# W_dec regrouped on chip, a new early memory layout, block 6's FFN in the experts' banks, two gate groups for blocks 1 to 7

## The diff under test

`Wp`, a copy of W_dec with k outermost, is made on the chip by DVE (the even groups of four k) and ACT (the odd ones), and PE's 30 matmuls read it. Six matmul calls on a constant tile ahead of them are left out. The early buffers are laid out anew: `Wp` shares its memory with the staging of h1 and h2, whose loads wait until U is done; other loads change their queue or place. The gates form three groups, (0,1), (1,4), (4,8), in place of four. ACT takes the scaling of the mixing weights from DVE. Block 6's FFN runs as a tail job "r" whole in banks 0 to 2, with memory of its own in the experts' buffers (mGs) where the others use G; block 7's halves "p" and "q" follow, p in FB behind block 5, q in banks 0 to 2 behind block 6. The lists of all engines are reordered; only PE's of block 7 is shown.

```diff
-    GROUPS = ((0, 1), (1, 2), (2, 5), (5, 8))
+    GROUPS = ((0, 1), (1, 4), (4, 8))
...
+        hs = sb("hs", [P, 4096], stack=early)
+        h1s, h2s = parts(hs, 2048, 2048)
+        Wp = hs[0:MU + 1, 0:KR * (D + 1)].rearrange("m (k i) -> m k i", k=KR)
...
+        TAIL = {"r": Tail(1, slice(0, T), 0, mGs[:, 0:FC, :], bank[0:3], 0),
+                "p": Tail(0, half[0], 0, G, FB, (NB - 2) * USES),
+                "q": Tail(1, half[1], 1, mGs[:, 0:FC, :], bank[0:3], USES)}
...
-                (7, "H0 H1 ~F1 -O6 -O7 ~F2 -XT =Z ~F3 B H2 H3 =Y H4 O0 ~F4 ~F5 ~F6 ~F7 H5 H6 O1 -Tt =YT H7 ~F8 ~F9 ~F10 ~F11 H8 -Ts "
-                    "O2 H9 H10 ~F12 =F0 O3 H11 -Th =F1 -Z =F2 H12 O4 H13 =F3 H14 O5 -Y H15 =F4 =F5 =F6 =F7 O6 O7 =F8 =F9 -YT XT "
-                    "=F10 =F11 =F12 -F0 -F1 Tt -F2 Ts Th -F3 Z -F4 -F5 -F6 -F7 Y -F8 -F9 -F10 YT -F11 Fq0 -F12 Fq1 Fp0 Fq2 Fp1 Fq3 "
-                    "Fp2 Fq4 Fp3 Fq5 Fq6 Fq7 Fp4 Fp5 Fp6 Fp7 Fq8 Fq9 Fq10 Fp8 Fq11 Fp9 Fp10 Fp11 Fq12 Fp12"),
+                (7, "H0 H1 ~F1 =Ts -O6 H2 ~F2 =Th H3 -O7 H4 ~F3 =Z H5 B -XT ~F4 ~F5 ~F6 H6 ~F7 H7 =Y -Tt H8 H9 O0 -Ts ~F8 ~F9 O1 "
+                    "-Th =YT ~F10 H10 ~F11 -Z ~F12 =F0 H11 H12 O2 H13 =F1 O3 H14 -Y H15 =F2 O4 O5 =F3 -YT O6 O7 XT -Fr0 =F4 =F5 =F6 "
+                    "-Fr1 =F7 Tt -Fr2 Ts =F8 =F9 Th -Fr3 Z =F10 Y -Fr4 -Fr5 =F11 YT -Fr6 -Fr7 =F12 Fp0 -Fr8 Fp1 -Fr9 -Fr10 -Fr11 "
+                    "Fp2 Fq0 -Fr12 Fp3 Fq1 Fq2 Fp4 Fp5 Fq3 Fp6 Fp7 Fq4 Fq5 Fq6 Fq7 Fp8 Fp9 Fp10 Fp11 Fq8 Fq9 Fq10 Fq11 Fp12 Fq12"),
...
-            lx(1)
-            lx(2)
-            load(h1s[:, :], A["h1T"], ld_w[1])
-            load(h2s[:, :], A["h2T"], ld_w[2])
-            load(xTr[0][:, :], A["xT"][:, 3 * T:5 * T], ld_x[0])
             load(xTr[1][:, :], A["xT"][:, 5 * T:8 * T], ld_x[1])
+            load(W2[:, :, :].rearrange("p n d -> p (n d)"), A["W2T"], ld_w2)
             load(w3s[:, :], A["w3T"], ld_w[3])
+            sp.wait_ge(u_even, 4)
+            sp.wait_ge(u_odd, 4)
+            load(h1s, A["h1T"], ld_w[1])
+            load(h2s, A["h2T"], ld_w[2])
...
-            pe.wait_ge(warm_ready, 1)
-            for _ in range(WARM):
-                pe.matmul(bank[6][:, :], Uall[:, 0:P], Uall[:, 0:T], start=True, stop=True)
             pe.wait_ge(setup0, 1)
-            pe.wait_ge(ld_wd, 48)
-            wd = Wd[0:MU + 1, :].rearrange("m (i k) -> m k i", k=KR)
             for k in range(KR):
+                if k % 8 == 0:
+                    pe.wait_ge(wd_even, k // 8 + 1)
+                elif k % 8 == 4:
+                    pe.wait_ge(wd_odd, k // 8 + 1)
...
-                mm = pe.matmul(bank[k // 4][:, (k % 4) * B:(k % 4 + 1) * B], wd[:, k, 0:D], muT[:, :], start=True, stop=True)
+                mm = pe.matmul(bank[k // 4][:, (k % 4) * B:(k % 4 + 1) * B], Wp[:, k, 0:D], muT[:, :], start=True, stop=True)
...
-            def F_half(passes, h, b, k):
+            def F_tail(passes, j, b, k):
...
                 def free(use):
                     m = use - 3
-                    if m < 0 and h == 0:
-                        bank_free(b * USES + use)
-                    elif m < 0:
+                    if m < 0 and j is TAIL["p"]:
+                        bank_free(j.at + use)
+                    elif m < 0 and j is TAIL["r"]:
                         pe.wait_ge(x1_ready, NB)
                         pe.wait_ge(m_gelu, NB * NH)
+                    elif m < 0 and m + USES < 4 * FC:
+                        pe.wait_ge(p_g[j.s], m + USES - 2 * FC + 1)
+                    elif m < 0:
+                        pe.wait_ge(p_out[j.s], 1)
...
+            act.wait_ge(setup0, 1)
+            act.wait_ge(ld_wd, 48)
             load(earlyP[:, :], A["earlyP"], ld_small)
-            load(W2[:, :, :].rearrange("p n d -> p (n d)"), A["W2T"], ld_w2)
+            wd = Wd[0:MU + 1, :].rearrange("m (i k) -> m k i", k=KR)
+            for q in range(1, 8, 2):
+                act.activation(Wp[:, 4 * q:min(4 * q + 4, KR), :], wd[:, 4 * q:min(4 * q + 4, KR), :], ACT.Copy).then_inc(wd_odd, 1)
+            for b in (1, 2):
+                load(keep[b][:, :], A["xT"][:, b * T:(b + 1) * T], x_in[b])
+            load(xTr[0][:, :], A["xT"][:, 3 * T:5 * T], ld_x[0])
...
-            dve.memset(Uall[:, 0:T], 1.0).then_inc(warm_ready, 1)
...
+            wd = Wd[0:MU + 1, :].rearrange("m (i k) -> m k i", k=KR)
+            dve.wait_ge(ld_wd, 48)
+            for q in range(0, 8, 2):
+                dve.tensor_copy(Wp[:, 4 * q:4 * q + 4, :], wd[:, 4 * q:4 * q + 4, :]).then_inc(wd_even, 1)
```

More of the change, by code:

```diff
@@ L1 @@
+from collections import namedtuple
 from contextlib import ExitStack
@@ L17 @@
 MASKED = -3.0e38
+Tail = namedtuple("Tail", "s cols n G ring at")
 class Chain:
@@ L135, in build @@
         sa, syT = sz, sth
+        muT = sb("muT", [MU + 1, B], stack=early)
+        Vk = sb("Vk", [KR, P], stack=early)
+        onesf = sb("onesf", [2, P], stack=early)
+        pair = sb("pair", [32, BB], stack=early)
+        aw_e = sb("aw_e", [P, 6], stack=early)
+        awx = sb("awx", [P, 4], stack=early)
+        sbn = sb("sbn", [P, 3, 6], stack=early)
+        smv = sb("smv", [P, 3, 2], stack=early)
+        sve = sb("sve", [P, 3], stack=early)
+        srs = sb("srs", [P, 3], stack=early)
+        b2f = sb("b2f", [64 + 3 * E, P], stack=early)
         tab8f = sb("tab8f", [NI, P], stack=early)
@@ L173, in build @@
         early.close()
-        mG = [sb(f"mG{i}", [P, HC, T]) for i in range(NMG)]
+        mGs = sb("mG", [P, NMG * HC, T])
+        mG = [mGs[:, i * HC:(i + 1) * HC, :] for i in range(NMG)]
         gcm, gp = [None, None], [None, None]
         gcm[0] = sb("gcm0", [P, TT, 3 * P])
+        ct = sb("ct", [P, T])
         gp[0] = sb("gp0", [P, TT, 2 * P])
@@ L181, in build @@
         xh, tt, ss, hh = [norms[:, i, :, :] for i in range(4)]
-        gp[1] = sb("gp1", [P, TT, 2 * P])
-        gcm[1] = sb("gcm1", [P, TT, 3 * P])
-        ct, cs_, ch = [sb(f"c{k}", [P, T]) for k in "tsh"]
+        cs_, ch = [sb(f"c{k}", [P, T]) for k in "sh"]
         TH = sb("TH", [P, T])
@@ L260, in build, with tail_bank, tail_lo, tail_layer_done @@
         half = [slice(h * T2, (h + 1) * T2) for h in range(2)]
[L262 to L271, removed]
+        TAIL = {"r": Tail(1, slice(0, T), 0, mGs[:, 0:FC, :], bank[0:3], 0),
+                "p": Tail(0, half[0], 0, G, FB, (NB - 2) * USES),
+                "q": Tail(1, half[1], 1, mGs[:, 0:FC, :], bank[0:3], USES)}
+        def tail_bank(j, use):
+            return j.ring[(j.at + use) % 3][:, 0:j.cols.stop - j.cols.start]
+        def tail_lo(eng, j, k):
+            eng.wait_ge(p_lo[j.s], j.n * (FC + 4) + (k + 1 if k < FC else FC + (k - FC) // 2 + 1))
+        def tail_layer_done(eng, j, layer):
+            if j is TAIL["r"]:
+                eng.wait_ge(n_mm, (NB - 3) * NMM + (2 * FC, 3 * FC, NMM)[layer - 1])
+            else:
+                eng.wait_ge(p_mm[1], (2 * FC, 3 * FC, NMM)[layer - 1])
+        staged = (w12s[:, :], h1s, h2s, w3s[:, :])
         split = (w12, h1w, h2w, w3)
         def weights_done(eng, *ns):
-            eng.wait_ge(w_lo, max((1, 4, 3, 2)[n] for n in ns))
+            eng.wait_ge(w_lo, max((1, 3, 2, 4)[n] for n in ns))
         def wide(v, n):
@@ L534, in gm @@
                     pe.wait_ge(tc_lo, b + 1)
-                if b == 1:
                     pe.wait_ge(g96_ready, 1)
-                    pe.wait_ge(gd_ready, 1)
-                elif b == 2:
-                    pe.wait_ge(gd_ready, 2)
-                elif b == GROUPS[3][0]:
-                    pe.wait_ge(gd_ready, 3)
+                for g in range(1, NG):
+                    if b == GROUPS[g][0]:
+                        pe.wait_ge(gd_ready, g)
                 for t in range(TT):
@@ L587, in fold @@
                     pe.matmul(XL[:, 0:P], syT[:, n * B:(n + 1) * B], wsc[:, 2 + n, :], start=(n == 0), stop=(n == 2))
-                for n, w_ in enumerate((0, 1, 5)):
-                    mm = pe.matmul(XE[0:NI, 3 * P:4 * P], tbT[:, n, :], wsc[:, w_, :], start=(n == 0), stop=(n == 2))
+                for n, w_ in enumerate((3, 1, 2)):
+                    mm = pe.matmul(XE[0:NI, 3 * P:4 * P], tbT[:, n, :], wmix[:, w_, :], start=(n == 0), stop=(n == 2))
                 mm.then_inc(fold_mm, 1)
@@ L803, in _ @@
                 two = PASSES[0:2]
-                run(dict(steps, F=partial(F, two), Fp=partial(F_half, two, 0), Fq=partial(F_half, two, 1)), ORDER["PE"][branch:])
+                run(dict(steps, F=partial(F, two), Fr=partial(F_tail, two, TAIL["r"]), Fp=partial(F_tail, two, TAIL["p"]),
+                         Fq=partial(F_tail, two, TAIL["q"])), ORDER["PE"][branch:])
             with pe.Else():
@@ L901, in fhi @@
                 act.wait_ge(f_full, b + 1)
-                if b:
+                if b == LAST:
+                    act.wait_ge(p_mm[1], FC)
+                elif b:
                     act.wait_ge(n_mm, (b - 1) * NMM + FC)
+                else:
+                    act.wait_ge(tc_ready, NB)
```

(89 more changed lines are left out.)

132 lines of the change are left out of this document (58 added, 74 removed), and 110 rows, old and new, of the table ORDER.

## The computation

```python
def _L0_cond_ref(x, mu, W_dec, b_dec, V):            # mu 128x64, W_dec 64 x (129*30)
    U = (mu @ W_dec + b_dec).reshape(B, IN_DIM + 1, K)   # K = 30 is the inner index
    param = jnp.einsum('bik,kj->bij', U, V)
    return jnp.einsum('bsd,bde->bse', x, param[:, :-1, :]) + param[:, -1, :][:, None, :]
def _L0_ffn_ref(x, Wg, bg, W1, b1, W2, b2):          # 8 experts, hidden 256, top 2
    topk_scores, topk_idx = jax.lax.top_k(xf @ Wg.T + bg, 2)
    w = jax.nn.softmax(topk_scores, axis=-1)
    h = jax.nn.gelu(jnp.einsum('td,ehd->teh', xf, W1) + b1[None], approximate=False)
    o = jnp.einsum('teh,eoh->teo', h, W2) + b2[None]
    ...
def _L1_cond_ref(...):
    h = _ln(_ln(x, pw_g[ids], pw_b[ids]), cp_g[c], cp_b[c])
    t, s = _ln(x, tm_g[c], tm_b[c]), _ln(x, ms_g[m], ms_b[m])
    # m, n, r: x + a small MLP with layer norm of each sequence's three states
    cat = jnp.concatenate([w[0] * h, w[1] * t, w[2] * m, w[3] * n, w[4] * r, w[5] * s], axis=-1)
    return _mlp_ln(cat, int_W1, int_b1, int_W2, int_b2, int_g, int_be)
def _L1_ffn_ref(...):                                # width 128, hidden 512, ternary weights
    h = jax.nn.silu(_tlin(x, w1_w, w1_s)) * _tlin(x, w2_w, w2_s)
    h = jax.nn.gelu(_tlin(h, h1_w, h1_s), approximate=False)
    h = jax.nn.gelu(_tlin(h, h2_w, h2_s), approximate=False)
    return _tlin(h, w3_w, w3_s)
x = x + _L0_ffn_ref(_L0_cond_ref(x, ...), ...)
x = x + _L1_ffn_ref(_L1_cond_ref(x, ...), ...)
```

## Where the time went without the edit

| | before |
|---|---|
| median of 3 runs | 468.16 us (467.41 to 469.9) |
| the profiled execution's own time | 468.04 us |
| its span | 465.8 us |
| PE busy | 437.0 us, 94% |
| PE weight loads (PEld) | 286.4 us, 61% |
| DVE busy | 330.9 us, 71% |
| ACT busy | 274.4 us, 59% |
| share of PE in the chain that ended last | 71% |
| mean granted TensorE clock | 0.962 |

### One profiled run, no edit

How to read it: one execution, slowest core, us unless ns; L and a number is a source line. 1 busy time by engine, 2 the same in 40 slices (tenths; PEclk the granted TensorE clock), 3 DMA queues, 4 the chain that set the end, 5 groups by cost and what they waited for, 6 DMA issues and landing times.

```text
span 465.8 us, 5952 instructions
## 1 busy us (share of the span) xinstructions
PE 437.0 (94%) x1897; PEld 286.4 (61%) x1897; DVE 330.9 (71%) x699; ACT 274.4 (59%) x487; POOL 138.9 (30%) x135
## 2 busy tenths in 40 slices
PE   8997898999999999999999999999999999599796
PEld 4974455454455776577566765776477566357585
DVE  1269979898998797775786668586876655853853
ACT  0325465584486685458666864786486564555674
POOL 0004126976227820127018300175130045101000
PEclk9568799889999999999999999999999999999999
DMA  8951335636225324012423432106010202000000
GB/s 235 375 236 51 111 98 162 195 110 224 87 65 179 101 78 156 6 46 96 134 68 127 147 90 64 45 28 203 27 48 1 91 30 84 23 0 1 23 1 24
DMA packets 16846, 45.04 MB, mean 97 GB/s; under 512 B 3210, under 2 KB 5167, under 8 KB 16239
## 3 DMA queue, kind: packets, MB, share of 16 engines
q1 hardware_dynamic: 12528, 31.77, 20.8%
q0 software_dynamic: 3584, 10.49, 7.2%
q10 hardware_dynamic: 703, 2.40, 1.5%
HBM read 40.64 MB, written 4.03 MB: 96 GB/s over the span
## 4 chain that ended last, share of the span: by engine, by line
PE 71%; DVE 13%; ACT 6%; issue 4%; DMA 3%; POOL 1%; SPq 0%; another core or an unknown queue 0%; ACTq 0%; DVEq 0%; POOLq 0%
PE bank L720 21%; PE bank L618 19%; PE bank L610 6%; PE bank L666 5%; PE bank L705 5%; PE bank L795 3%; PE bank L756 3%; DVE mG L1114 2%; ACT mG L857 2%; DMA Wd<-b_dec_in 2%; PE bank L523 2%; PE bank L634 1%; DMA gwbs<-gate_w 1%; DVE bn L1124 1%; PE bank L673 1%
## 5 line engine op out<-in xcount | busy, mean ns | idle before, releaser
L618 PE MATMUL bank<-mG,W 128*128 128x512 f32 x256 | 125.1, 619 | 1.6 <-issue 1.0
L857 ACT ACTIVATE mG<-bank,keepP 128x512 f32<-128x512 f32 x128 | 85.0, 683 | 41.8 <-PE bank L610 25.5
L1378 POOL TENSOR_TENSOR rstd<-ve,mhalf 128x4 f32<-128x4 f32 x24 | 34.2, 1424 | 205.2 <-DVE ve L1130 205.0
L1114 DVE TENSOR_TENSOR mG<-mG,gwbs 128x1024 f32<-128x1024 f32 x64 | 78.0, 1228 | 7.9 <-ACT mG L857 4.1
L618 PEld LDWEIGHTS bank<-mG,W 128*128 128x128 f32 x256 | 49.5, 198 | 46.7 <-issue 42.6
L610 PE MATMUL bank<-ts,A 96*128 96x512 f32 x128 | 66.8, 550 | 3.5 <-ACT mG L857 3.0
L921 ACT ACTIVATE G<-bank,keepP 128x512 f32<-128x512 f32 x56 | 37.9, 692 | 36.9 <-PE bank L720 35.0
L720 PE MATMUL bank<-hA_h,h1w_h 128*128 128x512 f32 x112 | 45.7, 408 | 0.5 <-ACT G L921 0.5
L720 PE MATMUL bank<-hB_h,h2w_h 128*128 128x512 f32 x112 | 45.3, 404 | 0.7 <-DVE hB_l L1204 0.7
L720 PE MATMUL bank<-hB_l,h2w_h 128*128 128x512 f32 x112 | 43.9, 392 | 0.0
L720 PE MATMUL bank<-hA_l,h1w_h 128*128 128x512 f32 x112 | 43.9, 392 | 0.0
(11 more groups left out here) (223 smaller groups left out, 785.2 us busy)
## 6 DMA issues: line engine op xcount, KB each, us to landing
gwbs<-gate_w SPq DMA_DIRECT2D x32, 512.0 KB
keep<-xT_in SPq DMA_DIRECT2D x8, 256.0 KB, 4.2
outT<-keep SPq DMA_DIRECT2D x7, 256.0 KB, 2.1
t_split<-tsS SPq DMA_DIRECT2D x7, 192.0 KB
ts<-t_split SPq DMA_DIRECT2D x7, 192.0 KB
W1T<-W1T_in SPq DMA_DIRECT2D x1, 1024.0 KB, 10.1
W<-W2T_in ACTq DMA_DIRECT2D x1, 1024.0 KB, 13.9
h1s<-h1T_in SPq DMA_DIRECT2D x1, 1024.0 KB, 14.8
```

What stands on the lines that cost most here:

```text
L618: mm = pe.matmul(OACC[:, :], W2[:, e * HC + c, :], mG[n % NMG][:, c, :], start=False, stop=(e == E - 1 and c == HC - 1))
L857: act.activation(mG[e % NMG][:, c % HC, :], HM[n % 2][:, :], ACT.Gelu, bias=b1c[:, c:c + 1]).then_inc(m_gelu, 1)
L1114: dve.tensor_tensor(mG[n % NMG][:, :, :], mG[n % NMG][:, :, :], gwb[(n // 2) % 2][:, n % 2, :].unsqueeze(1).broadcast_to([P, HC, T]), ALU. ...
L1378: step(pool.tensor_tensor(rstd[:, n, :], ve[:, n, :], mhalf[:, :], ALU.pow))
```

## Expected

PE was taken to set the pace between start and tail, so gains come from less PE work or waiting at the two ends: 468.2 - 4 (start) - 4.5 (tail) - 0.5 (gates, scalings) = 459.2 us, range 453.5 to 465.5.

## Measured

New time over old: 0.9831, so faster.

| | before | after |
|---|---|---|
| median | 467.67 us (463.19 to 473.24, 10 runs) | 459.04 us (456.7 to 461.91, 10 runs) |
| the profiled execution's own time | 468.04 us | 459.26 us |
| its span | 465.8 us | 457.4 us |
| PE busy | 437.0 us, 94% | 422.3 us, 92% |
| share of PE in the chain that ended last | 71% | 80% |

The ratio after to before is 0.9831, with a 95% interval of 0.9787 to 0.9874: faster by about 8 us. Measured again on another chip, beside its own runs of the kernel before, the same kernel took 458.21 us against 469.05, a ratio of 0.9768 (0.9696 to 0.9839). Medians in this document are of all runs, and ratios leave out the slow ones, over 1.5% above the fastest run of the same kernel.

The account below looks back on a forecast made before the run.

Parts of the forecast that it names:

- The term for the tail: From 400 to 450 us, blocks 5 and 6's FFNs in two rings win back half of PE's 9.4 idle us: 4.5 us.
- the other two: The start, with contiguous W_dec weights, 4 us; the gate groups with the moved scalings, 0.5 us.
- The matmuls on constants are worth nothing: At the start: they end before W_dec lands at 9.79 us and never delay it, so leaving them out gains nothing.
- W_dec, read contiguously from a copy made on the chip and counted with 4 us: At the start: contiguous weights take 0.15 to 0.2 us an instruction, the stage 9 to 12 us against 16; 4 us counted.
- The gate groups, counted with 0.5 us: One chain of small DVE operations goes, for block 1 in exchange for a later gate; 0.5 us with the moved scalings.
- The strongest way to the other side: Low clock, slow W_dec loads, copies 1 us, middle waits 3 us, no tail gain: 472 us; slower by over 0.5%: 0.09.

## Review

### Why the prediction was right

It gave 459.2 us and a range of 453.5 to 465.5, and 459.04 us was measured. The term for the tail had the right cause and was too small; the other two were off by up to several us, in opposite directions, and one cost was left out.

**The main cause is the new tail, on the lists made for it.** The prediction counted 4.5 us, half of the 9.4 us that PE is idle from 400 to 450 us before, because blocks 5 and 6's FFNs in two rings give PE independent work. With the old tail put back into the changed kernel alone it took 466.28 us instead of 459.04, and side by side on another chip 464.03 instead of 458.21. So in its own surroundings the tail is worth 5.8 to 7.2 us, where the whole change brought 8.6; 5 us of it lie behind 380 us in the traces, and part of the rest may belong to the front, since no typical execution with the old tail was profiled. The trace shows the mechanism: from 395 to 410 us PE was busy 8.38 of 15 us before, with waits of 1.33, 1.73 and 1.29 us for DVE's part of block 5's last layer and block 6's first, and 14.97 of 15 after the change. The mis-sized term is the window: a good part of the hole lay ahead of 400 us, where the prediction did not look, or at its edge. From 380 to 450 us PE's idle time fell from 11.8 to 6.7 us. Inside the window the half that was counted back was near (9.4 to 5.65 us), since the new tail has a hole of its own: 4.6 idle us at 422 to 432 us and 6.8 us of low clock behind it.

**The tail's gain depends on the lists ahead of it.** The prediction added it like a constant. With the new tail alone on the old kernel the time was 475.64 us, 6 us slower than the 469.61 us of the old kernel on that chip: PE waited 3.4 us for DVE at the junction of the old lists and the new, was busy 55.02 of 60 us from 325 to 385 us instead of 58.59, and came to 380 us with 71.24 us of work left instead of 63.76.

**"The matmuls on constants are worth nothing" does not hold.** These are the six matmul calls on a constant tile that kept PE busy while W_dec was landing. The argument was that they end before W_dec lands and delay nothing. That is true, and misses what they do to the clock. Put back into the changed kernel they made it 454.69 us instead of 459.04 or 458.21; with strided weights it was 457.38 against 459.39. Leaving them out costs between 1.4 and 4.8 us, whichever pair is taken, though the intervals of each pair overlap a little. What is shown is their effect at the head: the first eight instructions of the W_dec stage take 0.26 us each without them and 0.14 with them, and the first tm (the matmuls that use W_dec's result) starts at 26.58 us without them and at 24.82 with them. The Trainium skill says, in "TensorE: Matmul & The Clock Gate", section "What's actually happening", that "the default state is throttled, and activity releases the throttle"; by that rule PE starts at 1.2 GHz without them, and the pace in this trace agrees (0.26 us for each of the first eight), though its clock column shows 1.00 there for want of a record. How the head's gain reaches the end is open. The low clock ended at 35.2 us in the changed kernel and at 28.1 with the matmuls put back, but it ended at 30.5 and 30.0 us in two executions with the same head, and at 39.9 in one that had the matmuls. And PE's lead of about 3 us at 35 us was gone by 80 us; the 5 us that it had at 90 us came from a hole that was missing (below).

**W_dec, read contiguously from a copy made on the chip and counted with 4 us, won little.** The stage runs from 10.40 to 25.80 us instead of 9.79 to 26.46, and tm starts 0.65 us earlier. The failed step is the pace: 0.15 to 0.2 us an instruction was taken from the matmuls on constants, whatever the clock. Strided weights go at 0.25 us at both clocks, as the prediction said. Contiguous ones do depend on it: 0.14 us at full clock (eight in 1.13 us), but 0.24 us (16 in 3.78 us) at the low pace, and with the matmuls on constants gone the stage began at that pace. With the strided reads put back alone the kernel took 459.39 us instead of 459.04. In all pairs regrouping is worth 0.3 to 3.7 us, in none clearly more than nothing.

**The gate groups, counted with 0.5 us, are worth 3 to 6 at most.** With four groups as before and the words placed with some care the kernel took 464.75 us, and 474.74 with a first, poor placing. In the better placing PE's gates of the next group wait up to 3.5 us at a time, 5.0 in all, for the choice of the group before to leave its bank. The old kernel, with four groups as well, has no such wait, so a good part of the 3 to 6 us may be placing, and the 0.5 us is not refuted. In the trace the changed kernel gets its lead in the front in this stretch: at 35 us its PE has as much work left as before (376.89 and 376.75 us), at 80 us it has 7.1 us less, and at 115 us 6.4. In that stretch PE was busy 39.57 of 45 us before, at clock 0.89, and 42.41 at clock 0.96 in the changed kernel. How much of this is gates and how much the new order was not split further.

**Given back: the 80 to 90 us stretch.** 3 us of the lead are lost there and won again by 115 us. ACT waits 7.21 us for a small operation of GpSimd (nmr, of the layer norm), and PE is busy 3.90 of 10 us, where it was busy 8.70 before. GpSimd is late because one of its gathers took 10.57 us. With the matmuls on constants back PE was busy 9.76 us in that window, and the gather took 2.56 us. But with them back and W_dec strided as well it took 10.57 us again and PE was busy 3.90, and with the old tail, whose lists are the same here, 2.56 and 10.00. So the hole goes with none of the edits as such; that small shifts in time bring it on is a guess. It blurs every comparison of a few us here, that of the two tails too.

**The strongest way to the other side** (472 us) wanted 3 us of waits in the middle, slow W_dec loads with copies of 1 us, and no gain in the tail. The loads were nearly as slow as before and the copies cost 0.6 us, but the middle, 115 to 380 us, moved by under half a us in all, and the tail did gain.

So the sum was met partly by luck: the tail 1.3 to 2.7 us too small, the gates too small by up to 5.5, W_dec too large by 0.3 to 3.7, and a cost of some 1.4 to 4.8 us at the head of the program left out.

### What to carry to other kernels

When PE idles at the end, look for the place where one job's last layer and the next job's first share one ring and one helper engine; a second ring pays there (6 us here), but here it did so only with the order of the blocks ahead made for it (alone it cost 6 us). Before matmuls "on nothing" are dropped, compare the pace of one and the same operation before and after them: work that delays nothing can still set the clock of what follows (0.14 against 0.26 us an instruction here). Look in the traces of both kernels where the gain is made: a lead at the head can be gone, and another one come from a stretch that the edit did not touch. In a program with lists placed by hand, a part that is undone without placing its words anew measures the placing (15.7 us here) and not the part (at most 6).

### What the runs showed of the hardware

**Strided weight loads hide the clock.** A 65x128 float32 stationary operand with 120 bytes between its columns takes 0.25 us an instruction at the full and at the low clock. Contiguous, it takes 0.14 us at the full clock and 0.22 to 0.26 at the low pace. So contiguous weights gain at most 0.03 us an instruction while the clock is low, and 0.11 at the full one.

**The clock column before its first record.** The changed kernel's trace shows 1.00 up to 35.2 us, and its tm matmuls run at 0.056 us each (3.59 us for 64), as at 0.50; behind 35.2 us they take 0.036 (1.15 us for 32). Pace decides where there is no record.

**The low clock at the head ends at different times.** In six executions that begin with the same idle PE and the same regrouped W_dec stage the full clock came at 30.0, 30.5, 34.7, 35.2, 35.5 and 38.1 us.

**A gather that takes four times as long.** GpSimd in the timeline of the changed kernel, and the ACT operation that waited in the end:

```profile
64.31 10.57 POOL L1398 DMA_INDIRECT gp<-pgb_in,ixall  x1 [0.30 <-issue]
...
78.16 4.93 POOL L1401 DMA_INDIRECT gcm<-ctm,ixcm  x1 [0.30 <-issue]
...
87.02 1.50 ACT L885 ACTIVATE norms<-bank,nmr,rstd 128x128 f32<-128x128 f32 x4 [7.21 <-POOL nmr L1419]
```

The same gather in the kernel with the matmuls on constants put back:

```profile
62.57 2.56 POOL L1402 DMA_INDIRECT gp<-pgb_in,ixall  x1 [0.30 <-issue]
```

And with W_dec strided and the matmuls on constants put back:

```profile
64.23 10.57 POOL L1393 DMA_INDIRECT gp<-pgb_in,ixall  x1 [0.30 <-issue]
```

It took 10.56 us in the second trace of the changed kernel too, 2.56 and 2.55 us with the old tail, whose list of operations at that time is the same, and 3.89 us with W_dec strided alone. In all three traces with some 10.57 us DVE is busy without a gap from 65 to 75 us, mostly with operations of two inputs. In the others it leaves a gap, of 0.89 or 0.90 us with the short gathers and of 0.46 us with that of 3.89. The Trainium skill, in "SBUF — State Buffer", section "A bandwidth-pool intuition that's wrong (but worth ruling out)", tells of a DMA from GpSimd's queue that takes about 620 ns alone and about 3100 ns beside a DVE `tensor_copy`, because GpSimd can't write its descriptors while DVE holds the shared port. The rows fit that only in part: with the old tail the gather of 2.56 us was over at 66.27 us and the gap of 0.90 us began at 66.96. No run here took DVE's work away, so the cause is not shown.
